# Another order of the transposed rows in SBUF: image row outermost, column innermost

**Profile.** How to read it: one execution, slowest core, us unless ns; L and a number is a source line. 1 busy time by engine, 2 the same in 40 slices (tenths; PEclk the granted TensorE clock), 3 DMA queues, 4 the chain that set the end, 5 groups by cost and what they waited for, 6 DMA issues and landing times.

```text
span 264.1 us, 8714 instructions
## 1 busy us (share of the span) xinstructions
PE 234.2 (89%) x3972; PEld 166.1 (63%) x3972; DVE 172.2 (65%) x310; ACT 125.4 (47%) x225; POOL 19.0 (7%) x17
## 2 busy tenths in 40 slices
PE   7989999999899999889998999899999877949950
PEld 6668666766565689877687982238688654623510
DVE  2976674966667775774145322566689878775974
ACT  2752004557713225514144326985657978541344
POOL 9400000100000003000000000000000000003320
PEclk9999999999999999998999555999999999897995
DMA  7940000150000100000000000000000000000004
GB/s 239 343 102 5 2 5 4 21 212 2 2 2 2 42 4 2 2 0 2 4 2 2 0 0 2 2 0 2 2 0 2 2 4 0 2 0 2 1 0 179
DMA packets 3444, 7.98 MB, mean 30 GB/s; under 512 B 592, under 2 KB 1872, under 8 KB 3280
## 3 DMA queue, kind: packets, MB, share of 16 engines
q1 hardware_dynamic: 3408, 7.43, 8.7%
HBM read 6.24 MB, written 1.18 MB: 28 GB/s over the span
## 4 chain that ended last, share of the span: by engine, by line
PE 70%; DVE 11%; ACT 10%; issue 5%; DMA 2%; POOLq 0%; SPq 0%; DVEq 0%; ACTq 0%
PE ps L537 10%; PE ps L428 10%; PE ps L762 5%; PE ps L747 5%; PE ps L778 3%; PE ps L966 3%; PE ps L806 3%; PE ps L792 3%; PE ps L875 2%; PE ps L695 2%; PE ps L903 2%; PE ps L463 2%; PE ps L858 2%; PE ps L433 2%; DMA arena<-x 2%
## 5 line engine op out<-in xcount | busy, mean ns | idle before, releaser
L428 PEld LDWEIGHTS ps<-pack 128*128 128x128 f32 x296 | 36.9, 202 | 7.2 <-issue 5.9
L428 PE MATMUL ps<-pack 128*128 128x128 f32 x296 | 40.7, 292 | 0.6 <-DVE arena L1037 0.6
L537 PE MATMUL ps<-arena,folded 32*64 32x288 f32 x768 | 26.2, 406 | 0.1
L537 PEld LDWEIGHTS ps<-arena,folded 32*64 32x64 f32 x768 | 17.1, 130 | 5.8 <-issue 0.8
L1538 ACT ACTIVATE row_boxes<-ps 128x768 f32<-128x768 f32 (+1 forms) x21 | 18.1, 906 | 0.0
L419 POOL TENSOR_TENSOR arena<-arena,bufs 128x288 f32<-128x288 f32 x8 | 6.4, 794 | 144.2 <-ACT bufs L1551 144.2
L1294 DVE SCALAR_TENSOR_TENSOR arena<-row_boxes,arena 128x768 f32<-128x768 f32 (+1 forms) x11 | 11.9, 1079 | 6.1 <-ACT row_boxes L1538 6.1
L762 PE MATMUL ps<-pack,arena 50*128 50x106 f32 x128 | 14.3, 416 | 0.8 <-DVE arena L208 0.8
L762 PEld LDWEIGHTS ps<-pack,arena 50*128 50x128 f32 x128 | 14.1, 308 | 1.1 <-DVE arena L208 1.1
L1535 ACT ACTIVATE arena<-ps 128x768 f32<-128x768 f32 (+1 forms) x11 | 10.0, 908 | 9.0 <-PE ps L875 5.2
L1493 ACT ACTIVATE arena<-ps 128x424 f32<-128x424 f32 x28 | 12.5, 542 | 2.5 <-PE ps L778 2.4
(11 more groups left out here) (239 smaller groups left out, 441.1 us busy)
## 6 DMA issues: line engine op xcount, KB each, us to landing
pack<-pack_dram SPq DMA_DIRECT2D x1, 1450.0 KB, 6.0
x_in<-x SPq DMA_DIRECT2D x16, 72.0 KB, 6.5
out<-arena SPq DMA_DIRECT2D x3, 384.0 KB, 2.4
arena<-x SPq DMA_DIRECT2D x1, 768.0 KB, 4.6
pack<-pack_dram SPq DMA_DIRECT2D x1, 737.0 KB, 7.2
pack<-pack_dram SPq DMA_DIRECT2D x1, 560.0 KB, 5.7
arena<-x SPq DMA_DIRECT2D x1, 384.0 KB, 5.1
pack<-pack_dram SPq DMA_DIRECT2D x1, 320.0 KB, 5.8
```

What stands on the lines that cost most here:

```text
L428: pe.matmul(ps[:, at, 0:P], operand, operand, start=True, stop=True)
L537: ins = pe.matmul(ps[64 * e:64 * e + 64, 4 * f + c, 0:STRIP], CW[q, g, tap].rearrange("p w m -> p (w m)"), src, start=(at == 0), stop=(at ...
```

**Old kernel.**

- median of 3 runs: 267.63 us (265.91 to 267.75)
- profiled execution, its own time: 265.84 us
- its span: 264.1 us
- PE busy: 234.2 us, 89%
- PEld (weight loads) busy: 166.1 us, 63%
- DVE busy: 172.2 us, 65%
- ACT busy: 125.4 us, 47%
- chain that ended last: PE 70%, DVE 11%, ACT 10%, issue 5%, DMA 2%
- chain, L762 alone: 5% of the span
- L762 on PE: 128 records, 14.3 us busy, 142.2 to 156.5 us
- mean granted TensorE clock: 0.93 of full

**Computes.**

```python
x = conv_general_dilated(x, w, (1, 1), ((p, p), (p, p)))          # 48x48 -> 50x50
x = x + b_conv[None, :, None, None]
x = x + bias[None, :, None, None]
g = float(UP)
x = _sep_pass(x, up_filter, axis=2, up=UP, pad=(PAD[2], PAD[3]), gain=g)
x = _sep_pass(x, up_filter, axis=3, up=UP, pad=(PAD[0], PAD[1]), gain=g)
x = jnp.where(x >= 0, x, SLOPE * x) * GAIN
x = _sep_pass(x, down_filter, axis=2, down=DOWN)
x = _sep_pass(x, down_filter, axis=3, down=DOWN)
```

**Modification.** The tile of the transposed rows keeps its size and its values. Its order was (e, h, i, m), with m, the index by which the products select, innermost; it becomes (m, e, h, i). The 128 weights of one product stood 32 elements (128 bytes) apart and now stand side by side. The copies wrote 16 adjacent elements at a time and now write elements 128 elements (512 bytes) apart. What they read in PSUM, their number and shapes, and the products are the same.

```diff
         Z, ZT = regions(0, B * ZROWS * ZS, P * 32)
         z = Z.rearrange("p (b r s) -> p b r s", b=B, s=ZS)
         PD, T1, YU = regions(0, 64 * P, 64 * US, P * US)
-        zt = ZT.rearrange("p (e h i m) -> p h i e m", e=2, h=2, m=32)
+        zt = ZT.rearrange("p (m e h i) -> p h i e m", e=2, h=2, m=32)
...
         def image_quad(m):
 
-            return ZT.rearrange("p (k m) -> p k m", m=32)[:, :, m]
+            return ZT[:, P * m:P * (m + 1)]
```

**Forecast.** It took TensorE to bound the product and the rows behind it. Terms: 5.6 + 3 - 0.5 = 8 us less if the clock holds, some 3 us if not; weighed, about 7 us, giving 260.6 us, range 256.5 to 265.0.

**After the run.** Faster: a run takes 3.1% less time than it did.

The changed kernel takes 259.02 us (median of 4 runs, 257.82 to 259.17) against 267.44 us; the ratio is 0.9688, with a 95% interval of 0.9647 to 0.9729. It is 8.4 us faster by the medians. The span of the profiled execution fell from 264.1 to 257.3 us, 6.8 us. The 128 weights of one product are 32 rows of two windows (h) for the two channels of a pair (e).

The account below looks back on a forecast made before the run.

Parts of the forecast that it names:

- The clock does not set the pace: Product that raises the columns: 12 loads start per us at full and half clock, so the 128-byte stride was held the cause.
- Size of the gain in the product: Product that raises the columns: a load every 66 ns, about 8.5 us in all, 5.6 us less, all on the path.
- The clock held: Product and rows behind it: a busier array may hold the full clock, about 60%; the rows then gain about 3 us.
- 10% on each: Copies ahead of the transposes, now writing 512 bytes apart: no more than 10% longer each, under 0.5 us added.
- its own main argument: Weight loads of the product: the stride of 128 bytes between weights makes them slow, 308 ns against 186 ns with adjacent weights.
- The course that it named for a slower kernel: Copies take twice as long, 5 us more; the clock falls, loads gain only 2 us: 270.5 us; slower by over 1%: 0.07.
- some 3 us if it falls: Whole kernel if the clock falls all the same: the product's end runs slower than 66 ns a load, some 3 us gained.

**Why the prediction was right on the whole, and where it missed.**

**Main cause.** The kernel, whose weights for one product now stand side by side instead of 128 bytes apart, got 8.4 us faster (267.44 to 259.02 us) because the weight loads of the product that raises the columns were slowed by the distance between neighbouring weights and no longer are. A load of 128 weights took 308 ns at 128 bytes apart and 188 ns side by side, and the product went from 14.3 to 7.4 us, all of it on the chain. The clock, which no longer fell in the product, gave another 3.0 us in the passes behind it, and slower copies ahead took back 2.4 us. With the layout set so that the weights stood 8 bytes apart a load took 193 ns, and at 16 bytes apart 326 ns. The Trainium skill, page "SBUF — State Buffer", section "Specifications (TRN2)", states lines of 16 bytes with at least two hits wanted per line for full bandwidth; by that rule, float32 values may stand 8 but not 16 bytes apart, and these runs agree.

**The clock does not set the pace.** The prediction read this from 12 loads in a window of one us at full and at half granted clock. The conclusion held: the 3 us before the fall of the clock and the 3 us behind it count 28 and 30 loads, and with weights 16 bytes apart one-us windows on both sides of the fall again count 12. But 12 is not a pace, as the prediction took it. Such a count includes loads that only reach into the window; 128 loads in 14.3 us are 8.9 per us, a load every 112 ns. The forecast itself used 110 ns, so the error did not enter its sum.

**Size of the gain in the product.** The forecast took the ratio of two load durations in the old profile, 308 and 186 ns, times the old pace of 110 ns, for 66 ns a load and 5.6 us. The duration was right (188 ns). The pace came out at 7.40 us / 128 = 58 ns, so the gain was 6.9 us, 1.3 us more. What was mis-sized is the step from duration to pace: the pace fell by a factor of 1.9, the duration by 1.6. Loads overlap: at 308 ns each and one every 112 ns some 2.8 were in flight at a time, afterwards some 3.3 (188 by 58), so the pace does not follow the duration in proportion.

**The clock held.** The forecast gave this 60% and about 3 us in the row passes behind. It held at full through the stage, and the way from the end of the product to the next products after the sampling shrank from 28.6 to 25.6 us, 3.0 us. That slow loads are what lets it fall is supported on both sides. With loads of 188 to 193 ns (weights side by side, the same with the loops of the copies exchanged, the same with padded rows, and weights 8 bytes apart) the clock stayed full in the product, and that way took 25.5 to 25.6 us. With loads of 308 and 326 ns (128 and 16 bytes apart) it fell 2.9 and 2.2 us into the product, and the way took 28.6 and 28.3 us, although the copies were fast in both. TensorE had waited 0.8 to 1.3 us for the last copies just ahead in all six, so that wait does not decide it. The whole executions fit: the mean granted clock was 0.925 to 0.950 in 14 of the kernel before and 0.943 in the one with weights 16 bytes apart, and 0.955 to 0.982 in 13 of the four kernels with fast loads.

**The copies were the miss.** The forecast allowed 10% on each, under 0.5 us. A wide copy rose by 50% on VectorE (682 to 1025 ns) and by 75% on ScalarE (589 to 1033 ns), and as they bound the transposes the product started 2.4 us later. The prediction named no row for its 10%: the wide copy that it read (682 ns) writes 16 adjacent elements at a time, and it took the price of a jump for nearly nothing though its own main argument was that jumps cost a reader of SBUF. The course that it named for a slower kernel had this mechanism, at about twice the size: 0.7 us more for a copy and 5 us in all, where 0.34 and 0.44 us and 2.4 us came out. With the loops of the copies exchanged, so that they write adjacent elements into the same layout, they took 681 and 594 ns, and the product started 7.2 us after the first transpose instead of 9.5 us. With rows padded to a stride of 528 bytes they stayed slow (1071 and 1080 ns), so it is not the power of two.

**The sum.** Forecast if the clock holds: 5.6 + 3 - 0.5 = 8 us, and some 3 us if it falls. Weighed by its own 60% that is 6 us (0.6 x 8 + 0.4 x 3), or 261.6 us, and not the 7 us that the prediction wrote. In the profiled executions it was 6.9 + 3.0 - 2.4 = 7.5 us, less 0.7 us that the rest of the kernel took more. The total of 259.02 us lies close to the 260.6 us forecast partly by luck: two misses, +1.3 us in the product and -1.9 us in the copies, lean against each other, and the slip in the weighing moved the forecast 1 us toward the result.

**What stays open.** The repair of the copies is shown in the stage but not in the total. The kernel with exchanged loops took 253.75 to 259.92 us in four runs, and the one with weights 8 bytes apart and copies in pairs 259.15 us. The granted clock falls to half some 17 us ahead of the first transpose, for 3.4 us in three profiles, for 6.8 us in two, and not at all in the one with weights 16 bytes apart, and what that costs (1.6 us in the kernel with pairs) is nearly as large as the 2.4 us looked for. What brings it, and why its length differs, is not shown. For loads the distances tried are 4, 8, 16 and 128 bytes; for writes, runs of 14 to 16, pairs and single elements.

**What to carry to other kernels.**

When a layout serves a writer and a reader, let the float32 weights of a load stand at most 8 bytes apart and let a copy write at least two adjacent elements at a time: either make the reader's order adjacent and let the copies walk the strided side in PSUM, or interleave pairs. Judge a TensorE stage by its time divided by its loads and by the mean of a load, not by busy shares: 128 loads in 14.3 us and in 7.4 us both read as 1.00 busy. Do not read a pace off a short window's count either, as it includes what only reaches in: 12 stood for 8.9 per us. A stage that is slow for another reason can also cost the clock of the stage behind it (here 3 us), so read the granted clock past the end of what the change touches.

**What the hardware showed that was not expected.**

- The penalty of a weight load is a step between 8 and 16 bytes, not a slope: 188 ns at 4 bytes, 193 at 8, 326 at 16, 308 at 128.
- Writes of VectorE and ScalarE pay as well: 1025 and 1033 ns for 512 elements that each jump, 684 and 616 ns for pairs, 681 and 594 ns for runs of 14 to 16. Reads from PSUM 128 bytes apart cost them nothing.
- The two engines differ by 93 ns on adjacent writes (682 and 589) and by 8 ns on jumping ones (1025 and 1033), as if the write side set the time; that reading is not tested.
- TensorE's granted clock fell 2.2 and 2.9 us into a product with loads of 326 and 308 ns, whose records show PE and PEld 1.00 busy.
